# Four bias additions of GpSimd taken out of the attention slots and put together ahead of them

## The edit

In groups 0 to 2, the four bias additions for the next group's chunks, each with its wait for the normalised rows, were issued one in each slot, behind `ln2_rstd`. Now all four are issued together, behind the group's last weight piece (`pre_lo`) and ahead of the first slot's state update. Group 3 has none.

```diff
@@ group(g) of GpSimd
                     pre_lo(u0 + 1)
+                if not last:
+                    for c in range(GC):
+                        pool.wait_ge(norm1_done, (g + 1) * GC + c + 1)
+                        add_bias((g + 1) * GC + c)
                 for c in range(GC):
                     n = g * GC + c
                     if c > 0:
...
                         state(n, c)
                     if c > 0:
                         ln2_rstd(n - 1)
-                    if not last:
-                        pool.wait_ge(norm1_done, n + GC + 1)
-                        add_bias(n + GC)
                     if c == GC - 1:
                         token_sums(g * GC)
```

## The computation

```python
ga = (2 * (ga >= 0) - 1) * jnp.maximum(jnp.abs(ga), 0.25)
gb = (2 * (gb >= 0) - 1) * jnp.maximum(jnp.abs(gb), 0.25)
h = _layernorm(x, axis=-1) * (1 + ca) + sa
x = x + ga * attn(h)      # qkv projection, chunked attention with a carried state, out @ Wout + bout
h = _layernorm(x, axis=-1) * (1 + cb) + sb
x = x + gb * ffn(h)       # tanh(0.7978845608 * (g + 0.044715 g^3)) * g * 0.5 + g * 0.5, times up, times down
```

## Where the time went without the edit

| | |
|---|---|
| median of 3 runs (lowest to highest) | 1244.98 us (1243.87 to 1246.18) |
| profiled execution, its own time | 1243.87 us |
| its span in the profile | 1242.1 us |
| mean granted TensorE clock | 0.99 of full speed |
| TensorE busy (matmul) | 1189.9 us, 96% |
| VectorE busy | 931.0 us, 75% |
| ScalarE busy | 580.2 us, 47% |
| GpSimd busy | 404.1 us, 33% |

### Profiler output for the unedited kernel

How to read it: one execution, slowest core, us unless ns; L and a number is a source line. 1 busy time by engine, 2 the same in 40 slices (tenths; PEclk the granted TensorE clock), 3 DMA queues, 4 the chain that set the end, 5 groups by cost and what they waited for, 6 DMA issues and landing times.

```text
span 1242.1 us, 25810 instructions
## 1 busy us (share of the span) xinstructions
PE 1189.9 (96%) x10238; PEld 829.5 (67%) x10238; DVE 931.0 (75%) x1328; ACT 580.2 (47%) x1021; POOL 404.1 (33%) x419
## 2 busy tenths in 40 slices
PE   5879999898899999999999999999999999999998
PEld 3346454545677777777777777777777777777775
DVE  6886787876588758876885788588768867885555
ACT  4515445461554435544544454445545444554443
POOL 0455766754235104312430352044115302520000
PEclk9978999999999999999999999999999999999999
DMA  9401201005011100100110111011001100100001
GB/s 336 155 2 35 82 15 64 33 18 205 1 35 35 35 18 34 35 18 18 35 34 19 34 35 35 1 35 46 23 18 34 34 18 18 47 4 1 35 34 68
DMA packets 27547, 55.28 MB, mean 45 GB/s; under 512 B 2496, under 2 KB 5568, under 8 KB 27328
## 3 DMA queue, kind: packets, MB, share of 16 engines
q1 hardware_dynamic: 27456, 54.03, 12.9%
HBM read 45.11 MB, written 8.91 MB: 43 GB/s over the span
## 4 chain that ended last, share of the span: by engine, by line
PE 80%; DVE 10%; ACT 4%; issue 3%; POOL 2%; DMA 0%; SPq 0%; ACTq 0%; DVEq 0%; POOLq 0%
PE banks L1280 47%; PE banks L1102 10%; PE banks L1104 10%; PE banks L1103 10%; DVE mp L948 1%; PE banks L1225 1%; DVE wb L823 1%; DVE small L781 1%; DVE wb L901 1%; DVE ht L790 1%; PE banks L1094 1%; PE banks L1089 1%; DVE h L877 1%; DVE ht L797 0%; ACT hc L547 0%
## 5 line engine op out<-in xcount | busy, mean ns | idle before, releaser
L1280 PE MATMUL banks<-h,wa 128*128 (+1 forms) x2688 | 299.0, 273 | 3.0 <-DVE mp L1050 2.9
L1280 PE MATMUL banks<-h,wb 128*128 (+1 forms) x2688 | 298.7, 273 | 0.0
L1280 PEld LDWEIGHTS banks<-h,wa 128*128 128x128 f16 x2688 | 262.8, 98 | 40.9 <-DVE mp L1050 3.2
L1280 PEld LDWEIGHTS banks<-h,wb 128*128 128x128 f16 x2688 | 262.9, 98 | 37.6 <-issue 0.8
L1038 DVE TENSOR_TENSOR banks<-banks,mp 128x512 f32<-128x512 f32 x64 | 44.7, 698 | 167.1 <-ACT mp L694 167.1
L1054 DVE TENSOR_TENSOR mp<-mp 128x512 f16<-128x512 f32 x128 | 152.9, 1219 | 3.5
L484 POOL TENSOR_TENSOR wb<-ht,wb 128x896 f16<-128x896 f32 (+1 forms) x48 | 85.1, 1793 | 137.7 <-ACT wb L673 137.7
L394 POOL TENSOR_TENSOR ht<-ht 128x256 f32<-128x256 f32 x28 | 20.3, 725 | 307.9 <-DVE ht L915 307.9
L703 ACT ACTIVATE mp<-banks 128x512 f32<-128x512 f32 x128 | 70.9, 596 | 100.5 <-DVE banks L1040 100.5
L1043 DVE SCALAR_TENSOR_TENSOR mp<-mp,banks 128x512 f32<-128x512 f32 x128 | 82.2, 684 | 46.4 <-ACT mp L703 46.4
L717 ACT CAST mp<-mp 128x512 f16<-128x512 f32 x128 | 79.0, 617 | 42.4 <-DVE mp L1050 42.1
(11 more groups left out here) (158 smaller groups left out, 1827.3 us busy)
## 6 DMA issues: line engine op xcount, KB each, us to landing
stage<-codes SPq DMA_DIRECT2D x48, 256.0 KB
stage<-scales SPq DMA_DIRECT2D x48, 256.0 KB
h<-wmod SPq DMA_DIRECT2D x6, 1024.0 KB, 8.7
wa<-w SPq DMA_DIRECT2D x1, 4608.0 KB, 15.6
xs<-x SPq DMA_DIRECT2D x4, 1024.0 KB, 8.6
out<-xs SPq DMA_DIRECT2D x16, 256.0 KB, 2.1
h<-wqkv SPq DMA_DIRECT2D x3, 1024.0 KB, 11.9
w<-wb SPq DMA_DIRECT2D x4, 448.0 KB, 2.9
```

What stands on the lines that cost most here:

```text
L1280: ins = T_.matmul(out_, w[ws], h[hs], start=start and m == 0 and th == 0 and k == 0, stop=False, skip_group_check=True)
```

## Measured

Slower: a run takes 0.58% more time than it did.

| | before | after |
|---|---|---|
| median (lowest to highest), 5 runs each | 1246.18 us (1243.87 to 1247.23) | 1252.27 us (1251.72 to 1254.15) |
| profiled execution, its own time | 1243.87 us | 1253.59 us |
| its span in the profile | 1242.1 us | 1251.8 us |
| mean granted TensorE clock | 0.99 | 0.981 |
| TensorE busy (matmul) | 1189.9 us | 1196.4 us |

The ratio of after to before is 1.0058, with a 95% interval of 1.0047 to 1.0068: the change costs 0.0058 x 1245 = 7.2 us (5.9 to 8.5). The two medians in the table alone would give 1.0049; with all 22 executions of the changed kernel on record, whose median is 1253.46 us, it is 1.0058. The number of instructions is the same.

What follows compares the result with a forecast made beforehand. Attention slots were taken as a ring through TensorE, ScalarE, VectorE and GpSimd, TensorE not the limit by itself; +7.6 + 1.5 - 3 - 2 gave about +4 us; predicted 1248.7 us, range 1245.0 to 1252.5.

Steps and rivals of the forecast that it cites:

- The wait for q: Slot 1 of groups 1 and 2: three more additions ahead of decayed q hold TensorE 3.8 us each, +7.6 us.
- The sum: Whole kernel: +7.6 + 1.5 - 3 - 2 = about +4 us, all of it reaching the end.
- Gains in slots 2 and 3: Decayed q starts 1.26 us earlier against VectorE; about 0.9 us in each group's slot 2, little in slot 3: -3 us.
- Gains at the group ends: Addition (1.24 us) leaves the chain ahead of the token sums; about half counted over three ends: -2 us.
- Group 0: Slot 1's q not late, but additions meet VectorE's four normalisations (2.90 us), so the mask product starts later: +1.5 us.

## Review

### Why the prediction was right in direction and too small in size

The main cause of the measured outcome: in groups 1 and 2, three more bias additions stand ahead of slot 1's decayed q in GpSimd's program order, and TensorE stood waiting for that q for 4.02 and 3.56 us, where it had waited 0.34 us. That is +7.2 us in the rows, and the low clock behind the two waits is another +2.8 us; small gains of 2.35 us in all are given back. With the same four additions put behind that q the kernel took 1245.35 us against 1245.59 before (ratio 1.0001); with the change it took 1252.27 us (ratio 1.0058).

**The wait for q, forecast 2 x 3.8 us: right.** Three additions of 1.26 us were forecast to come ahead of a q that TensorE takes at once. In group 2 the q ended 8.8 us behind the last weight piece and not 5.1 us, and the start-to-start time of slot 0 to slot 1 grew by 3.68 and 3.48 us. With the change kept to group 0 alone, the kernel took 1245.22 us against 1245.23.

**The clock behind the wait, not forecast: the step that failed.** The sum charged the idle time alone, gave the clock no term, and took all that follows at the speed of before. After the changed kernel's waits the granted clock stood at 0.50, the 1.2 GHz level, until 166 us in group 1, and the 32 products of the masked scores took 1.93 us and not 1.08. Slot 1 to slot 2 took 9.14 and 9.22 us and not 7.78: 1.36 + 1.44 = 2.8 us. With 15 products that nothing reads put into each wait, q was as late, those products took 1.08 us, slot 1 to slot 2 took 7.78 us, and the kernel's ratio fell from 1.0058 to 1.0035, which is 2.9 us (the intervals, 1.0047 to 1.0068 and 1.0020 to 1.0049, overlap slightly; the rows give the surer size). The Trainium skill, page "TensorE: Matmul & The Clock Gate", section "What's actually happening", states that the low clock is the default and that activity releases it, so an idle engine goes back to it; this case's traces agree, 0.50 behind the wait and 1.00 with the wait filled.

**Gains in slots 2 and 3, forecast 3 us, measured 1.25 us: mis-sized.** The prediction took what VectorE loses beside GpSimd (the low part, 1.75 us against 0.87 us) as lost on the path. The 0.87 us wasn't an undisturbed time either: GpSimd was at work beside it too, and in the changed kernel the same operation took 0.69 us. VectorE did get faster: in group 1 slot 2 its normalisation took 0.54 us and not 1.33, the low part 0.69 us and not 1.75. But from the decayed k on, TensorE has 4.4 us of scores and output projection of its own before the q products (161.11 to 165.50 us before, 165.65 to 170.05 after), and only what VectorE was late beyond that came back, 0.46 us a group in groups 1 and 2, 0.92 us. In group 0 the two slots gave 0.33 us.

**Gains at the group ends, forecast 2 us, measured 2.85 us: right in kind.** With the addition gone from the chain ahead of the token sums they gave 0.63 and 0.55 us behind groups 1 and 2 and 1.67 us behind group 0. The last is more than the 1.24 us of the addition; what else came back there stays open.

**Group 0, forecast +1.5 us, measured +1.75 us: right.** Four additions were forecast to meet VectorE's four normalisations. The normalisations took 4.52 us and not 2.90, and slot 0 to slot 1 grew by 1.75 us; slots 2 and 3 and the group's end gave back 2.0 us, so the group's net was -0.25 us. The Trainium skill, page "SBUF — State Buffer", section "Who interferes with whom", states that VectorE in its two-port modes, and a VectorE operation that reads two inputs from SBUF, contend with GpSimd for a shared port pair, and of the two-port modes that whoever issues first holds the pair for the whole instruction. The traces agree that such operations delay each other: with the batch put ahead of the weight sums, four VectorE operations of 0.68, 0.53, 1.08 and 0.41 us took 1.75, 1.49, 2.15 and 1.49 us, each longer by less than the 1.27 us of one addition.

**The sum.** Forecast: +7.6 (wait) + 1.5 (group 0) - 3 (slots) - 2 (group ends) = about +4 us, or 1249.1 us; the time named was 1248.7 us. The rows of the two traces in the same order: +7.16 + 1.75 - 1.25 - 2.85, and +2.80 for the clock, = +7.6 us; the timed runs give +7.2 us (5.9 to 8.5). Of the 3.5 us that were missed, 2.8 are the clock and 1.75 the gains in the slots, less 1.0 us by which the other three terms together were off the other way. The median of five, 1252.27 us, is just under the upper end of the range (1252.5); that of all 22 executions on record, 1253.46 us, is 1 us above it. The range had no room set aside for the clock, so its coming near is luck. The profiled executions differ by 9.7 us; 2.3 us of that lies behind group 3's first slot, and with the change kept to group 0 alone, a kernel with the median of before took as long there (961.9 us against the changed kernel's 960.96), so it can't be put down to the change.

Open: with two additions ahead instead of four the kernel still took 1250.12 us (ratio 1.0043); 1.21 us in group 1 and 0.59 us in group 2 lie in the stretch of the wait for q, and 1.66 and 1.02 us appeared between the last slot and the next group, where VectorE and GpSimd met in another order. How these meetings fall was not settled one by one.

### What to carry to other kernels

Moving work earlier on an engine that is two thirds idle is not free: look for the next thing that another engine takes from it, and for the slack between the two in the rows, since all that is put ahead of it beyond that slack is a wait. Here there was none: TensorE already waited 0.34 us for that q. To a longer wait of TensorE add the low clock behind it: here 1.36 us behind one of 4.02 us and 1.44 us behind one of 3.56 us, and nothing behind one of 1.54 us, when two additions were ahead instead of four. And before a gap of an engine is filled, see who is busy in it: an idle stretch of 5.08 us of GpSimd was one in which VectorE was on the path, and four additions there lengthened four VectorE operations by 4.2 us.

### What the runs showed of the hardware that was not expected

- Idle TensorE time of the same length left the clock high in one execution and low in another. At the start of the MLP part a wait of 2.18 us was followed by 1.00 in the profiled execution of before, and one of 2.19 us by 0.59 in that of the changed kernel. The first window is that of before, the second that of the changed kernel:

```profile
316.00:318.00 2.00, 2.00 (x11) 0.88 (x9) 0.07 (x1) 1.04 (x2) 0.85 (x2) 1.00 0.00 0
```

```profile
322.00:324.00 2.00, 1.57 (x6) 1.17 (x7) 0.01 (x1) 0.29 (x1) 1.48 (x4) 0.59 0.00 0
```

- GpSimd's additions in a row and VectorE's operations shared the time rather than one side holding all of it, and what seems to count is the kind of VectorE operation, not how busy VectorE is. Four additions took 4.95 us with the batch behind slot 1's q, with VectorE busy for 4.29 us of it; the longest VectorE operation there, the masking of the scores, took 2.29 us as elsewhere. With the batch ahead of the weight sums they took 6.61 us (1.44 to 2.11 us each), and each of four VectorE operations grew by 0.96 to 1.08 us. In group 2 of the changed kernel it was 5.40 us, with VectorE busy for 3.81 us.
